# Eight staging buffers for weights and four buffers for finished output tiles, in a graph layer with per-head expert attention

## The chip, the cores and the metric

The kernel runs on one core of a Trainium2 chip. The metric is the device time of one execution, in microseconds (us). The program has one launch, all inputs start in device memory (DRAM), and the output is written there.

## The reference

```python
x = x + _L0_gnn_ref(_layernorm(x), edge_index, W, b)      # x is 1250 x 1024
x = x + _L0_ffn_ref(_layernorm(x)[None], w_q, w_k, w_gate, value_experts, output_experts)[0]

# _L0_gnn_ref: 40000 edges and one loop per node
h = x @ W
out = segment_sum(h[src] * (dinv[src] * dinv[dst])[:, None], dst) + b      # then relu

# _L0_ffn_ref: 8 heads of 64, 8 experts
gates = sigmoid(x @ w_gate)                  # (head, node, expert)
gm = one_hot(argmax(gates)) * gates          # one expert per head and node
values = einsum('bhne,ehdk,bnd->bhnk', gm, value_experts, x)
attn = softmax(causal(q k^T * SCALE))
out = einsum('bhij,bhjk->bhik', attn, values)
out = einsum('bhne,ehkd,bhnk->bhnd', gm, output_experts, out).sum(heads)
```

## The kernel before

The 1250 rows are padded to ten tiles of 128 (`TILES`). The first quarter of the run is the graph part: the edges are counted into a dense matrix by one-hot products in blocks of 32 (`onehot_0` and `onehot_1` are two sets of one-hot tiles, used in turn), then the matrix is multiplied with h. Behind it comes the part with experts, in which the change acts. It works head by head, and float32 products are made of a high and a low part, three matmuls for one (`three`, or `dense` for the products with x).

Weights come in chunks of 128 x 512 floats (256 KB). SyncE (SP) loads a chunk into one of the `RAW` raw buffers (`load_chunks`); ScalarE (ACT) copies its high part into a slot of the ring `ring_hi` (`split_hi`), VectorE (DVE) its low part into `ring_lo` (`split_lo`) and with this frees the raw buffer (semaphore `chunk_lo`). The load of chunk n waits until chunk n - `RAW` is split. The kinds of chunks per head are eight for the values (V, loaded in 256-byte rows by L513), two for queries and keys (QK, L500) and eight for the output experts (O, L493, in two halves). Their order in the raw buffers is V(g+1), QK(g+1), O(g-1), V(g+2), and so on. SP issues in that order too, and one more transfer stands in its queue: `load_sorted`, which brings the attention's rows back from DRAM, sorted by expert (L700).

The loop over g does three things at once:

- `values_and_attention(g)`: TensorE (PE) makes the values of head g+1, ten tiles of 24 matmuls, and between them the attention of head g. DVE finds row maxima (L1948) and picks the expert (L1927, `pick`), ACT makes the exponentials (L1017). In its second half the engines split O(g-1), chunks 0 to 3.
- `output(g-1)`: 17 output tiles (`CAP`) of 128 sorted rows (L1472, L1473), and between them the queries and keys of head g+1. For each tile ACT copies the left half of the result into an output buffer (L1117, `y_part`), DVE the right half (L2041), and GpSimd (POOL) adds the tile's rows to the output in DRAM by an indirect transfer with accumulation (L854, `scatter_y`). In the same loop both split O(g-1), chunks 4 to 7, at j = 0 to 3, and V(g+2), chunks 0 to 3, at j = 8 to 11.
- Behind it come V(g+2), chunks 4 to 7. Their ring slots are those of O(g-1), so they can be split only when the last output tile is multiplied.

Finished output tiles of heads 0 to 5 rotate over `Y_SET` = 6 buffers: two lie over `prob` (the attention's probabilities), three are their own, one lies over `picked`. A buffer is free for tile j when the transfer of tile j - 6 has landed (`y_free`, semaphores `y_out`). As buffers are shared, the second exponential of the next attention waits for the transfers from the two in `prob`, and its first picks for the one in `picked` (`sums_sent`). Heads 6 and 7 (`is_last`) have ten buffers elsewhere, and their output is interleaved with the last attention.

Of the kernel before, what the change touches and what calls it, by code (L numbers as in the profile page):

```python
# [83 lines left out]
RING, RAW = 14, 4  # L84
# [6 lines left out]
Y_SET, Y_LAST = 6, 10  # L91


def is_last(h):

    return h >= HEADS - 2
# [28 lines left out]
def plan_chunks():  # L125

    first, used, raw, free, held = {}, {}, {}, {}, {}
    n, dense = 0, 0
    in_raw = [0] * RAW
    for stage, h in STAGES:  # L130
        first[stage, h] = n
        for k, slot in enumerate(slots_of(stage, h)):
            kind, count = held.get(slot, ("dense", 0))
            if slot >= 16:
                kind, count = "dense", dense
            free[stage, h, k] = {kind: count}
            if stage == "O":
                held[slot] = ("tiles", CAP * (h + 1))
            else:
                dense += 1  # L140
                held[slot] = ("dense", dense)
                used[stage, h, k] = dense
            in_raw[n % RAW] += 2 if stage in ("O", "QK") else 1
            raw[stage, h, k] = n % RAW, in_raw[n % RAW]
            n += 1
    return first, used, raw, free
# [5 lines left out]
def chunk_number(stage, h, k):  # L152

    return CHUNK_FIRST[stage, h] + k
# [19 lines left out]
def build(nc, x, src, dst, gnn_w, gnn_b, w_q, w_k, w_gate, value_experts, output_experts, out):  # L174
    with ExitStack() as ctx:
# [32 lines left out]
        ring_lo = r.put("ring_lo", [P, RING, HALF], F32R)  # L208
        raw = r.put("raw", [P, RAW, HALF], F32)
# [40 lines left out]
        onehot = [onehot_0, r.put("onehot_1", [P, STATIC, SUB, P + KEYS], BF16)]  # L250
        edgeT = at("edgeT", ring_hi_at + 12 * HALF * 4, [P, GROUPS, 2 * SUB], F32)
        assert 4 * GROUPS * 2 * SUB <= 2 * HALF * 4
        pool_src = r.put("pool_src", [P, SUB], F32)
        key_offset = r.put("key_offset", [P, BLOCKS], F32)
# [46 lines left out]
        y_own = [r.put(f"y_own{i}", [P, D], F32) for i in range(3)]  # L301
# [9 lines left out]
        y_set = y_prob + y_own + [at("y_picked", shared_at, [P, D], F32)]  # L311
# [173 lines left out]
        def load_chunks(eng, stage, h, begin=0, end=KT):  # L485

            for k in range(begin, min(end, len(slots_of(stage, h)))):
                slot, _ = CHUNK_RAW[stage, h, k]

                wait(eng, chunk_lo, chunk_number(stage, h, k) - RAW + 1)  # L490
# [36 lines left out]
        def split_hi(act, stage, h, begin=0, end=KT):  # L527

            for k in range(begin, min(end, len(slots_of(stage, h)))):
                slot, times = CHUNK_RAW[stage, h, k]  # L530
# [10 lines left out]
        def split_lo(dve, stage, h, begin=0, end=KT):  # L541

            for k in range(begin, min(end, len(slots_of(stage, h)))):
                slot, _ = CHUNK_RAW[stage, h, k]
# [63 lines left out]
        def y_free(eng, h, j):  # L608

            b = j % y_cycle(h)  # L610
            wait(eng, y_out[b], 16 * y_before(h, j, b))
            if not is_last(h) and j == 5:
                eng.wait_ge(value_done, 10 * (h + 3))
# [33 lines left out]
        def _(sp):  # L647
# [12 lines left out]
            load_chunks(sp, "W0", 0, 0, RAW)  # L660
            load_x(2)
            load_x(3)
            load_chunks(sp, "W0", 0, RAW)
# [221 lines left out]
        def _(act):  # L885
# [63 lines left out]
            split_hi(act, "W0", 0, 2, RAW)  # L949
# [6 lines left out]
            split_hi(act, "W0", 0, RAW)  # L956
            sqrt_of(2, 2)
            h_part(0)
            for b in range(BLOCKS):
# [17 lines left out]
                if b == W1_AT:  # L977
                    split_hi(act, "W1", 0, 0, RAW)
                if b == W1_AT + 1:
                    split_hi(act, "W1", 0, RAW)  # L980
# [29 lines left out]
            def exps(g, i, w):  # L1010
# [4 lines left out]
                if i == 1 and g >= 2:  # L1015
                    sums_sent(act, g - 2, (0, 1))
# [576 lines left out]
        def _(dve):  # L1593
# [183 lines left out]
            for b in range(BLOCKS):  # L1777
# [13 lines left out]
                if b == W1_AT:  # L1791
                    split_lo(dve, "W1", 0, 0, RAW)
                if b == W1_AT + 1:
                    split_lo(dve, "W1", 0, RAW)
# [123 lines left out]
            def pick(g, t):  # L1918
# [4 lines left out]
                if t < 2 and g >= 3:  # L1923
                    sums_sent(dve, g - 3, (5,))
# [186 lines left out]
```

## Time and profile before

| | |
|---|---|
| median of three runs | 1509.48 us (1505.36 to 1515.45) |
| the profiled execution | 1508.11 us, span of the trace 1506.3 us |
| PE busy | 1278.8 us (85%) |
| DVE busy | 971.2 us (64%) |
| ACT busy | 630.8 us (42%) |
| POOL busy | 446.1 us (30%) |

All times are from the start of the span. An engine's idle time matters only where the chain of waits runs through it. PEclk is the granted clock of TensorE as a share of its full speed: 1.0 is 2.4 GHz, 0.5 is 1.2 GHz. "To landing" is the time from an issue of a transfer to the event that it is complete.

### The profile page before, as it was taken

The page shows a single profiled execution, that of the slowest core. Times are in us where ns is not written, and L with a number is a line of the kernel's source. Part 1 is how long each engine was busy: PE and PEld are TensorE (multiplying, and loading weights), DVE is VectorE, ACT ScalarE, POOL GpSimd, SP SyncE. Part 2 cuts the span into 40 slices and gives each one's busy share as a digit, 9 for nine tenths or more (in the row PEclk, how much of TensorE's full clock was granted, in tenths as well). Part 3 has the DMA queues.
Part 4 walks back from the last instruction along what each step waited for, and adds up shares of the span by engine and source line. Part 5 has one row for each costly group of instructions (what it writes and reads, how often), then busy time and mean ns, then how long its engine had stood idle before and what let it go on. Part 6 is the DMA issues. An engine that isn't in the chain of part 4 may idle for free.

```text
span 1506.3 us, 20150 instructions
## 1 busy us (share of the span) xinstructions
PE 1278.8 (85%) x6260; PEld 1009.9 (67%) x6260; DVE 971.2 (64%) x1886; ACT 630.8 (42%) x1171; POOL 446.1 (30%) x528
## 2 busy tenths in 40 slices
PE   5678897997999999998997999799699899946734
PEld 3446665786787777776785787678577777734532
DVE  7677877877366656766774667477466576646633
ACT  5667786113302323344343336234433443444432
POOL 4355664000000003054024206302420540363336
PEclk9799999998999999998998999799899999976857
DMA  7000101231704012075138208412820750475428
GB/s 233 1 1 29 29 2 43 85 120 54 210 35 130 22 35 74 16 131 126 54 60 161 77 14 149 104 58 55 163 80 15 138 144 29 82 158 95 71 76 137
DMA packets 126239, 124.17 MB, mean 82 GB/s; under 512 B 98455, under 2 KB 98455, under 8 KB 124087
## 3 DMA queue, kind: packets, MB, share of 16 engines
q1 hardware_dynamic: 103991, 76.55, 17.5%
q0 software_dynamic: 22144, 46.32, 17.5%
q8 instruction: 55, 0.90, 0.3%
q14 instruction: 49, 0.40, 0.1%
HBM read 62.43 MB, written 90.69 MB: 102 GB/s over the span
## 4 chain that ended last, share of the span: by engine, by line
PE 53%; DVE 12%; DMA 10%; issue 4%; ACT 2%; POOL 1%; POOLq 0%; SPq 0%; DVEq 0%; ACTq 0%
PE bank L635 10%; PE bank L637 10%; PE bank L636 10%; DMA raw<-L_ffn_value_experts_dram 8%; PE bank L1335 5%; PE bank L1472 3%; PE bank L1473 3%; DVE rowstat L1948 2%; PE bank L1209 2%; PE bank L1416 2%; PE bank L1417 2%; DVE v_raw L1931 2%; DVE pT_lo L1973 2%; PE bank L1210 1%; PE bank L1217 1%
## 5 line engine op out<-in xcount | busy, mean ns | idle before, releaser
L635 PE MATMUL bank<-ring_hi,xT_hi 128*128 128x512 f32 x800 | 344.4, 431 | 30.7 <-DVE ring_lo L554 26.7
L637 PE MATMUL bank<-ring_hi,xT_lo 128*128 128x512 f32 x800 | 319.6, 399 | 0.0
L636 PE MATMUL bank<-ring_lo,xT_hi 128*128 128x512 f32 x800 | 319.1, 399 | 0.0
L635 PEld LDWEIGHTS bank<-ring_hi,xT_hi 128*128 128x128 f32 x800 | 155.5, 194 | 61.0 <-DVE ring_lo L554 28.9
L637 PEld LDWEIGHTS bank<-ring_hi,xT_lo 128*128 128x128 f32 x800 | 153.9, 192 | 34.0
L854 POOL DMA_INDIRECT out_dram<-y_prob,tok x36 | 58.5, 1624 | 386.1 <-DVE y_prob L2041 374.0
L636 PEld LDWEIGHTS bank<-ring_lo,xT_hi 128*128 128x128 f32 x800 | 155.3, 194 | 20.1
L1026 ACT ACTIVATE pT_hi<-bank 128x512 fp32r<-128x512 f32 x120 | 71.6, 598 | 203.4 <-PE bank L1217 203.4
L1948 DVE TENSOR_REDUCE rowstat<-bank 128x1 f32<-128x256 f32 (+4 forms) x80 | 76.4, 955 | 109.7 <-PE bank L1420 109.7
L1017 ACT ACTIVATE prob<-bank,rowstat 128x256 f32<-128x256 f32 (+4 forms) x80 | 72.1, 901 | 140.3 <-DVE rowstat L1952 139.9
L1973 DVE TENSOR_TENSOR pT_lo<-bank,pT_hi 128x512 fp32r<-128x512 f32 x120 | 80.3, 685 | 52.7 <-ACT pT_hi L1026 52.7
L539 ACT ACTIVATE ring_hi<-raw 128x512 fp32r<-128x512 f32 x97 | 58.6, 627 | 119.8 <-DMA raw<-L_ffn_value_experts_dram 55.3
L554 DVE TENSOR_TENSOR ring_lo<-raw,ring_hi 128x512 fp32r<-128x512 f32 x89 | 59.4, 689 | 73.3 <-ACT ring_hi L539 72.6
L1680 DVE TENSOR_SCALAR onehot<-iota,now,key_offset 128x320 bf16<-128x320 f16 x320 | 98.3, 371 | 8.1 <-issue 5.7
L854 POOL DMA_INDIRECT out_dram<-y_own,tok x54 | 90.2, 1670 | 20.3 <-issue 10.5
L1931 DVE TENSOR_REDUCE v_raw<-picked 128x64 f32<-128x512 f32 x80 | 86.1, 1076 | 2.7
L830 POOL DMA_INDIRECT o_dram<-o_rows,row_at x80 | 79.5, 993 | 24.5 <-issue 21.0
L1209 PE MATMUL bank<-pT_hi,vv 128*128 128x256 f32 x240 | 69.7, 312 | 19.9 <-DVE pT_lo L1973 19.1
L787 POOL TENSOR_SCALAR dyn<-iota,pool_src 128x128 bf16<-128x128 f16 x92 | 59.6, 658 | 90.7 <-PE bank L1276 88.9
L1254 PE MATMUL bank<-onehot 128*128 128x320 bf16 x320 | 63.8, 312 | 25.5 <-DVE onehot L1680 12.2
L635 PE MATMUL bank<-xT_hi,ring_hi 128*128 128x512 f32 (+3 forms) x216 | 78.8, 365 | 4.7 <-DVE ring_lo L554 4.0
L823 POOL COPY o_rows<-ids 128x10 int32<-128x10 int32 (+2 forms) x9 | 2.7, 301 | 268.9 <-ACT o_rows L1096 268.9
(235 smaller groups left out, 2722.9 us busy)
## 6 DMA issues: line engine op xcount, KB each, us to landing
raw<-L_ffn_value_experts_dram SPq DMA_DIRECT2D x64, 256.0 KB, 6.3
raw<-_ffn_output_experts_dram SPq DMA_DIRECT2D x128, 128.0 KB, 2.8
o_dram<-o_sorted SPq DMA_DIRECT2D x8, 1096.5 KB, 7.9
o_sorted<-o_dram SPq DMA_DIRECT2D x8, 1096.5 KB, 5.3
h<-in_x_dram SPq DMA_DIRECT2D x9, 512.0 KB, 6.0
xres<-in_x_dram SPq DMA_DIRECT2D x9, 512.0 KB, 3.6
out_dram<-xres SPq DMA_DIRECT2D x9, 512.0 KB, 2.6
raw<-in_L_gnn_W_dram SPq DMA_DIRECT2D x16, 256.0 KB, 3.9
```

Of the source, the lines that this page charges most:

```text
L635: return [pe.matmul(acc_ap, w_hi, m_hi_ap, start=start, stop=False), pe.matmul(acc_ap, w_hi, m_lo_ap, start=False, stop=False), pe.matmul( ...
L636: pe.matmul(acc_ap, w_hi, m_lo_ap, start=False, stop=False),
L637: pe.matmul(acc_ap, w_lo, m_hi_ap, start=False, stop=stop)]
L830: pool.indirect_dma_start(o_dram[h][:, :], bass.IndirectOffsetOnAxis(ap=row_at[:, t, h:h + 1], axis=0), rows_of(h)[:, t, :], None).then_in ...
L854: pool.indirect_dma_start(out[:, :], bass.IndirectOffsetOnAxis(ap=tok[:, h % 2, j:j + 1], axis=0), y_tile_of(h, j)[:, :], None, bounds_che ...
L1017: act.activation(prob[:, i % 2, 0:w], bank[:, 2:5, :].rearrange("p b c -> p (b c)")[:, 0:w], ACT.Exp, bias=rowstat[:, 0, i % 2:i % 2 + 1], ...
L1209: pe.matmul(o, vv[:, u, :], pT_hi[:, nj % 2, cols(jj, 2 * P)], start=u == 0, stop=False)
L1335: last = pe.matmul(bank[:, 2 * (t % 2) + n, :], a[:, t % 2, u, :], of[:, u, cols(n, HALF)], start=(begin and u == 0), stop=(end and u == T ...
L1680: return dve.tensor_scalar(to, iota[:, :], of, key_offset[:, b:b + 1], ALU.subtract, ALU.is_equal)
L1931: dve.tensor_reduce(v_raw[:, t, :], mul.rearrange("p e c -> p c e"), AX_X, ALU.add).then_inc(value_done, 1)
L1948: dve.tensor_reduce(rowstat[:, 2, i % 2:i % 2 + 1], bank[:, 2:5, :].rearrange("p b c -> p (b c)")[:, 0:w], AX_X, ALU.max).then_inc(max_don ...
L1973: dve.tensor_tensor(pT_lo[:, n % 2, :], bank[:, 5 + n % 2, :], pT_hi[:, n % 2, :], ALU.subtract).then_inc(pT_lo_done, 1)
```

## The change

The raw buffers for all but the graph part's weights become eight (`RAW` = 8), while those for the graph part stay four (`FEW` = 4). A second set of one-hot tiles (`onehot_1`) lies in the four new ones, which nothing else uses as long as edges are counted. The room is paid with two of the own output buffers, so that `Y_SET` is 4: one own, two over `prob`, one over `picked`. The order over the buffers and the waits on them follow. `load_sorted` stands behind six chunks of O and no longer behind four. No arithmetic is changed.

```diff
-RING, RAW = 14, 4
+RING, RAW, FEW = 14, 8, 4
...
-Y_SET, Y_LAST = 6, 10
+Y_SET, Y_LAST = 4, 10
...
-            in_raw[n % RAW] += 2 if stage in ("O", "QK") else 1
-            raw[stage, h, k] = n % RAW, in_raw[n % RAW]
+            slot = n % (FEW if stage in ("W0", "W1") else RAW)
+            in_raw[slot] += 2 if stage in ("O", "QK") else 1
+            raw[stage, h, k] = slot, in_raw[slot], last[slot]
+            last[slot] = n + 1
...
-        onehot = [onehot_0, r.put("onehot_1", [P, STATIC, SUB, P + KEYS], BF16)]
+        onehot = [onehot_0, at("onehot_1", raw_at + FEW * HALF * 4, [P, STATIC, SUB, P + KEYS], BF16)]
...
-        y_own = [r.put(f"y_own{i}", [P, D], F32) for i in range(3)]
+        y_own = [r.put(f"y_own{i}", [P, D], F32) for i in range(1)]
...
-        y_set = y_prob + y_own + [at("y_picked", shared_at, [P, D], F32)]
+        y_set = y_own + y_prob + [at("y_picked", shared_at, [P, D], F32)]
...
-                slot, _ = CHUNK_RAW[stage, h, k]
-
-                wait(eng, chunk_lo, chunk_number(stage, h, k) - RAW + 1)
+                slot, _, before = CHUNK_RAW[stage, h, k]
+
+                wait(eng, chunk_lo, before)
...
-            if not is_last(h) and j == 5:
+            if not is_last(h) and j == 3:
                 eng.wait_ge(value_done, 10 * (h + 3))
...
-                load_chunks(sp, "O", g - 1, 0, 4)
+                load_chunks(sp, "O", g - 1, 0, 6)
                 load_sorted(g - 1)
-                load_chunks(sp, "O", g - 1, 4)
+                load_chunks(sp, "O", g - 1, 6)
...
-                    sums_sent(act, g - 2, (0, 1))
+                    sums_sent(act, g - 2, (1, 2))
...
-                    sums_sent(dve, g - 3, (5,))
+                    sums_sent(dve, g - 3, (3,))
```

On ACT, in the output of head 1, tiles 2 to 7 (L1117 is the copy of a tile, `y_out` with a number is the wait for the buffer's last transfer, L1110 and L536 to L539 are the splits between them), the kernel before has:

```order
414 L1117 ACTIVATE y_own_120<-bank 128x512 [waits y_out2,y_pe0]
415 L536 ACTIVATE ring_hi<-raw 64x512 [waits chunk_used,raw_in3]
416 L537 ACTIVATE ring_lo<-raw 64x512
417 L1117 ACTIVATE y_own_121<-bank 128x512 [waits y_out3,y_pe0]
418 L536 ACTIVATE ring_hi<-raw 64x512 [waits chunk_used,raw_in0]
419 L537 ACTIVATE ring_lo<-raw 64x512
420 L1117 ACTIVATE y_own_122<-bank 128x512 [waits y_out4,y_pe0]
421 L1110 ACTIVATE s_hi<-bank 128x512 [waits y_pe1,s_pe]
422 L1117 ACTIVATE y_picked<-bank 128x512 [waits value_done,y_out5,y_pe0]
423 L1117 ACTIVATE y_prob_127<-bank 128x512 [waits y_out0,y_pe0]
```

The changed kernel has at the same place (its line numbers are four higher):

```order
414 L1121 ACTIVATE y_prob_126<-bank 128x512 [waits y_out2,y_pe0]
415 L540 ACTIVATE ring_hi<-raw 64x512 [waits chunk_used,raw_in7]
416 L541 ACTIVATE ring_lo<-raw 64x512
417 L1121 ACTIVATE y_picked<-bank 128x512 [waits value_done,y_out3,y_pe0]
418 L540 ACTIVATE ring_hi<-raw 64x512 [waits chunk_used,raw_in0]
419 L541 ACTIVATE ring_lo<-raw 64x512
420 L1121 ACTIVATE y_own_120<-bank 128x512 [waits y_out0,y_pe0]
421 L1114 ACTIVATE s_hi<-bank 128x512 [waits y_pe1,s_pe]
422 L1121 ACTIVATE y_prob_125<-bank 128x512 [waits y_out1,y_pe0]
423 L1121 ACTIVATE y_prob_126<-bank 128x512 [waits y_out2,y_pe0]
```

Nothing is moved here; what is changed is that tile 4 (row 420) now takes the buffer of tile 0 and waits for its transfer, where it had a buffer of its own.

On SP, the queue of loads around `load_sorted` of head 0 (L700, L704), the kernel before has the last chunk ahead of it and the four behind it as:

```order
67 L493 DMA raw_53<-n_L0_ffn_output_experts_dram 64x512 [waits chunk_lo]
68 L493 DMA raw_53<-n_L0_ffn_output_experts_dram 64x512
69 L700 DMA o_sorted_149<-o_dram0 128x2193 [waits rows_out0]
70 L493 DMA raw_53<-n_L0_ffn_output_experts_dram 64x512 [waits chunk_lo]
71 L493 DMA raw_53<-n_L0_ffn_output_experts_dram 64x512
72 L493 DMA raw_53<-n_L0_ffn_output_experts_dram 64x512 [waits chunk_lo]
73 L493 DMA raw_53<-n_L0_ffn_output_experts_dram 64x512
74 L493 DMA raw_53<-n_L0_ffn_output_experts_dram 64x512 [waits chunk_lo]
```

The changed kernel has:

```order
68 L497 DMA raw_53<-n_L0_ffn_output_experts_dram 64x512 [waits chunk_lo]
69 L497 DMA raw_53<-n_L0_ffn_output_experts_dram 64x512
70 L497 DMA raw_53<-n_L0_ffn_output_experts_dram 64x512 [waits chunk_lo]
71 L497 DMA raw_53<-n_L0_ffn_output_experts_dram 64x512
72 L497 DMA raw_53<-n_L0_ffn_output_experts_dram 64x512 [waits chunk_lo]
73 L497 DMA raw_53<-n_L0_ffn_output_experts_dram 64x512
74 L704 DMA o_sorted_147<-o_dram0 128x2193 [waits rows_out0]
75 L497 DMA raw_53<-n_L0_ffn_output_experts_dram 64x512 [waits chunk_lo]
```

Two more chunks of O (four transfers) stand ahead of the sorted rows; the waits named `chunk_lo` are now for the chunk eight places back.

## Rows read from the trace of the kernel before

**Rows 1.** The page: busy time of the engines, and the granted clock in 40 slices

```profile
PE 1278.8 (85%) x6260; PEld 1009.9 (67%) x6260; DVE 971.2 (64%) x1886; ACT 630.8 (42%) x1171; POOL 446.1 (30%) x528
...
PEclk9799999998999999998998999799899999976857
```

**Rows 2.** Chain of waits in order of time: start us, us, what; longest weight loads

```profile
657.83 25.07 DMA raw<-L_ffn_value_experts_dram
...
797.97 23.59 DMA raw<-L_ffn_value_experts_dram
...
930.12 22.68 DMA raw<-L_ffn_value_experts_dram
...
1062.22 24.16 DMA raw<-L_ffn_value_experts_dram
...
1183.40 21.90 DMA raw<-L_ffn_value_experts_dram
```

**Rows 3.** Waits of PE from 560 to 1350: us in total, times, longest

```profile
PE bank L635 <- DVE ring_lo L554: 26.7, 5, 10.2
PE bank L1472 <- DVE y_prob L2041: 15.4, 2, 9.3
...
PE bank L1416 <- DVE y_own L2041: 6.8, 1, 6.8
```

**Rows 4.** Windows with a low clock: length, PE, PEld, DVE, ACT, POOL busy, PEclk, DMA share

```profile
684.00:692.00 8.00, 6.79 (x18) 5.11 (x19) 7.74 (x11) 7.17 (x12) 5.37 (x4) 0.57 0.84 152
817.00:832.00 15.00, 10.66 (x38) 8.92 (x39) 4.33 (x10) 3.89 (x7) 1.29 (x3) 0.54 0.42 102
950.00:964.00 14.00, 11.42 (x38) 9.49 (x39) 4.29 (x11) 3.69 (x6) 2.04 (x3) 0.50 0.42 106
1082.00:1097.00 15.00, 9.19 (x33) 8.23 (x34) 3.25 (x9) 3.69 (x6) 1.46 (x3) 0.50 0.38 94
1205.00:1214.00 9.00, 6.39 (x16) 4.75 (x17) 7.79 (x10) 7.85 (x12) 4.97 (x4) 0.62 0.72 137
```

**Rows 5.** Timeline of SP: start, us, queue, line, count; V(4), all eight, then four

```profile
911.82 38.61 SPq L513 DMA_DIRECT2D raw<-L_ffn_value_experts_dram  x8
...
928.04 22.39 SPq L513 DMA_DIRECT2D raw<-L_ffn_value_experts_dram  x4
```

**Rows 6.** L513 from 929 to 931: one V chunk's time to landing

```profile
DMA to landing us min/median/max: 22.7/22.7/22.7
```

**Rows 7.** Timeline of PE, first matmul of chunk 4 [idle before, releaser]

```profile
950.54 0.80 PE L635 MATMUL bank<-ring_hi,xT_hi 128*128 128x512 f32 x1 [5.77 <-DVE ring_lo L554]
```

**Rows 8.** Windows of attention and of output, columns as in rows 4

```profile
830.00:905.00 75.00, 72.99 (x380) 59.56 (x379) 49.95 (x88) 25.70 (x49) 10.33 (x12) 0.99 0.15 46
...
908.00:947.00 39.00, 34.83 (x167) 27.70 (x165) 27.94 (x40) 22.50 (x36) 28.14 (x17) 1.00 0.94 168
```

**Rows 9.** L854 (scatters), time to landing: 905 to 912, 905 to 950, 1170 to 1212

```profile
DMA to landing us min/median/max: 6.2/6.2/6.2
...
DMA to landing us min/median/max: 6.2/7.9/10.2
...
DMA to landing us min/median/max: 6.2/9.7/10.9
```

**Rows 10.** Timelines of POOL and DVE: first scatter of head 2, its last copies

```profile
910.27 1.61 POOL L854 DMA_INDIRECT out_dram<-y_prob,tok  x1 [58.94 <-DVE y_prob L2041]
...
938.98 1.49 DVE L2023 TENSOR_TENSOR kl_st<-bank,kh_st 64x1280 fp32r<-64x1280 f32 x1
...
941.85 0.68 DVE L2041 COPY y_own<-bank 128x512 f32<-128x512 f32 x1
```

**Rows 11.** Timeline of ACT: second exponential of head 3's attention

```profile
964.06 0.48 ACT L1017 ACTIVATE prob<-bank,rowstat 128x256 f32<-128x256 f32 x1 [2.74 <-DVE rowstat L1952]
```

**Rows 12.** Chain of waits behind the output of head 5

```profile
1347.19 7.17 DMA raw<-_ffn_output_experts_dram
```

**Rows 13.** Transfer queues from 905 to 955: packets, MB, share of 16 engines

```profile
q1 hardware_dynamic: 9371, 2.36, 21.7%
```

More of the change, by code:

```diff
@@ L128, in plan_chunks @@
     n, dense = 0, 0
-    in_raw = [0] * RAW
+    in_raw, last = [0] * RAW, [0] * RAW
     for stage, h in STAGES:
@@ L208, in build @@
         ring_lo = r.put("ring_lo", [P, RING, HALF], F32R)
+        raw_at = r.next
         raw = r.put("raw", [P, RAW, HALF], F32)
@@ L249, in build @@
         a_end = r.next
-        onehot = [onehot_0, r.put("onehot_1", [P, STATIC, SUB, P + KEYS], BF16)]
+        onehot = [onehot_0, at("onehot_1", raw_at + FEW * HALF * 4, [P, STATIC, SUB, P + KEYS], BF16)]
+        assert 2 * STATIC * SUB * (P + KEYS) <= (RAW - FEW) * HALF * 4
         edgeT = at("edgeT", ring_hi_at + 12 * HALF * 4, [P, GROUPS, 2 * SUB], F32)
-        assert 4 * GROUPS * 2 * SUB <= 2 * HALF * 4
+        assert 4 * (GROUPS * 2 * SUB + BLOCKS) <= 2 * HALF * 4
         pool_src = r.put("pool_src", [P, SUB], F32)
-        key_offset = r.put("key_offset", [P, BLOCKS], F32)
+        key_offset = at("key_offset", ring_hi_at + 12 * HALF * 4 + 4 * GROUPS * 2 * SUB, [P, BLOCKS], F32)
         table_row = r.put("table_row", [1, BLOCKS], I32)
@@ L529, in split_hi @@
             for k in range(begin, min(end, len(slots_of(stage, h)))):
-                slot, times = CHUNK_RAW[stage, h, k]
+                slot, times, _ = CHUNK_RAW[stage, h, k]
                 wait(act, raw_in[slot], times * 16)
@@ L543, in split_lo @@
             for k in range(begin, min(end, len(slots_of(stage, h)))):
-                slot, _ = CHUNK_RAW[stage, h, k]
+                slot, _, _ = CHUNK_RAW[stage, h, k]
                 if stage == "O":
@@ L659, in _ @@
                 sp.dma_start(to[FULL_ROWS:ROWS, 0:REST], of[FULL_ROWS * ROW:E].rearrange("(g q) -> g q", g=1)).then_inc(edges_in, 16)
-            load_chunks(sp, "W0", 0, 0, RAW)
+            load_chunks(sp, "W0", 0, 0, FEW)
             load_x(2)
             load_x(3)
-            load_chunks(sp, "W0", 0, RAW)
+            load_chunks(sp, "W0", 0, FEW)
             for t in range(4, TILES):
@@ L948, in _ @@
             normalise_part(1)
-            split_hi(act, "W0", 0, 2, RAW)
+            split_hi(act, "W0", 0, 2, FEW)
             xT_hi_part(0, 0)
@@ L955, in _ @@
             last.then_inc(turned_act, 1)
-            split_hi(act, "W0", 0, RAW)
+            split_hi(act, "W0", 0, FEW)
             sqrt_of(2, 2)
@@ L977, in _ @@
                 if b == W1_AT:
-                    split_hi(act, "W1", 0, 0, RAW)
+                    split_hi(act, "W1", 0, 0, FEW)
                 if b == W1_AT + 1:
-                    split_hi(act, "W1", 0, RAW)
+                    split_hi(act, "W1", 0, FEW)
             for u in units_done(BLOCKS - 1):
@@ L1791, in _ @@
                 if b == W1_AT:
-                    split_lo(dve, "W1", 0, 0, RAW)
+                    split_lo(dve, "W1", 0, 0, FEW)
                 if b == W1_AT + 1:
-                    split_lo(dve, "W1", 0, RAW)
+                    split_lo(dve, "W1", 0, FEW)
             sums_of(TILES - 1)
```

## The prediction

> **What bounds the kernel now.** The page comes first: PE is busy 85% of the span, the others far less, and the granted clock is near full but for dips [rows 1]. So PE's stream sets the time, and what can be won is where it stands still or runs at a low clock. The chain of waits in order of time shows where in the part with experts it leaves the engines for long: five times for 22 to 25 us, each time on a load of value chunks, once per head from head 0's output to head 4's [rows 2]. These lengths are not stalls, since PE works beside the transfer for most of them. How long it stands still is in its waits: from 560 to 1350 it waits 26.7 us for the low part of a value chunk (outputs of heads 1 to 3) and 15.4 us for the copy of an output tile (once in the output of head 0 and once in that of head 4) [rows 3]. The second kind is the same cause in another place: there DVE and ACT split V chunks 0 to 3 between the tiles, a split waits for its load, and the copy queued behind it on the same engine is late.
>
> The mechanism, at head 2's output: chunks 0 to 3 of V(4) are issued from 911.82 on, as O's splits free raw buffers, but chunks 4 to 7 only from 928.04 on, when chunks 0 and so on are split [rows 5]. One of them then needs 22.7 us to land [rows 6], as the 16 transfer engines are 94% busy there, against 15% in the attention before [rows 8]. PE stands still for 5.77 us before the first of them, and 2.0 us more before the next [rows 7]. Behind the gap PE runs at 1.2 GHz: of 14 us it is granted 0.50, and it works for 11.42 us of them [rows 4].
>
> **What the change takes away.** Three terms, made against the profiled execution's 1508.1 us (the median of the runs is 1.4 us above it).
>
> 1. With eight buffers a V chunk waits for the O chunk eight places back. V chunks 0 to 3 follow O chunks 0 to 3, split in the attention where the transfer engines are 15% busy; V chunks 4 to 7 follow O chunks 4 to 7, which is when chunks 0 to 3 are issued now, 911.8 and on, and not 928. PE reaches them at about 944. Even with 22.7 us to landing they are there at about 941. So both kinds of wait go: 26.7 + 15.4 = 42.1 us.
>
> 2. The low clock that follows these gaps goes too. In a stretch at granted clock c, busy time b would be b x c at full clock, so it gives back b x (1 - c): 6.79 x 0.43 = 2.9, 10.66 x 0.46 = 4.9, 11.42 x 0.50 = 5.7, 9.19 x 0.50 = 4.6, 6.39 x 0.38 = 2.4; sum 20.5 us [rows 4]. The gap ahead of it is what the clock fell after; with shorter gaps in the output (in the window with 34.83 of 39 us busy it stayed 1.00 [rows 8]) I take it as staying up.
>
> 3. The queue of SP: two O chunks more ahead of the sorted rows. Their buffers are freed by V(g+1), split before the attention begins, and the sorted rows wait for POOL's transfers into it, so this costs nothing. O chunks 6 and 7 and all V chunks stand behind the sorted rows now; they are first needed by the fourth stage of splits and in the output, tens of us later. What hides the reuse of `onehot_1`: the graph part keeps its four buffers and its order, so I cost it at 0.
>
> Gross: 62.6 us.
>
> **What it costs.** Tile j's copy now waits for the landing of tile j - 4. In head 2's output the first scatter is issued at 910.27 and lands 6.2 us later, at 916.5 [rows 9, 10]. From there a buffer goes round with period L + 1.0: L from issue to landing, 0.7 for the copy, 0.3 until POOL issues. Tile 16 is in the same buffer as tiles 0, 4, 8 and 12, so its copy begins at 916.5 + 3 x (L + 1.0), ends 0.7 later, and I add 2.0 us for work that DVE does in order between the copies and can no longer do while it waits (the halves of q and k are 1.49 us each [rows 10]; an estimate). Before, that copy ended at 942.5 [rows 10]. So the output becomes longer by 3 x (L + 1.0) - 23.3:
>
> - L = 7: 0.7 us. L = 7.9, this output's median [rows 9]: 3.4. L = 9.7, the highest median of an output [rows 9]: 8.8.
>
> The nearest row is that of this output with V chunks loading all the time. Half of those go into the attention, but the loads of QK and two of O take the place of the later ones, and four tiles in flight wait less for each other than six. On the other side head 4 has a higher median [rows 9]. I take L = 8.3: 4.6 us per output, for five outputs 23 us.
>
> Head 5's output has no V chunks to load, but POOL scatters attention rows between its tiles, and PE already waits there 6.8 us for the last copy [rows 3]. That copy then waits for tile 12's landing instead of tile 10's, two issues later, about 5 us. Against it, chunks 4 to 7 of head 6's O are loaded before that output ends and not behind it, where the chain has 7.17 us of this load [rows 12]; a part lies beside splits, so I give back 2.5. Net cost 2.5 us, bounds 0 and 6.
>
> What else waits for scatters: the second exponential of the next attention (now for tiles 13 and 14) and the picks (for tile 15). Before, that exponential starts 21.5 us after the last copy [rows 10, 11]; without the stall (7.8 us) and with the 5.7 us of term 2 given back I reckon 8 us, less what the copies are late by. Tile 14's transfer is issued near the last copy's time and needs 8.3. So it is just covered or nearly so; if not, each us of delay costs one per head. The wait for `picked` at tile 3 instead of 5 is for picks that DVE has made before the output begins: nothing.
>
> Sum: 1508.1 - 62.6 + 23 + 2.5 = 1471.0 us.
>
> **The rivals.**
>
> *Landings stay long* (L = 9.2). For it speaks that 9.7 is seen in head 4's output [rows 9], and that each queue keeps work all through the output. Length per output 3 x 10.2 - 23.3 = 7.3, for five 36.5, and 4 in head 5's: 1508.1 - 62.6 + 40.5 = 1486 us. Against it: in this stretch six chunks with 256-byte rows (V 4 to 7, QK) take the place of eight, and the two of O are half done when it ends.
>
> The Trainium skill, in "DMA: Bandwidth & Descriptors", section on queues, rings and completion order, says that each transfer engine takes turns between the queues that have work, packet by packet. By that rule a scatter is slowed as long as any load is queued, however few bytes; the trace agrees in so far as the scatter's median is above its 6.2 us when alone with the first load [rows 9].
>
> *The transfer engines are the limit, not the buffers.* They are 94% busy in the output [rows 8]. If the output must wait for all that is queued there, only the moved part is won. Eight chunks take from 911.8 to about 953 with the scatters; they take 21.7% of the engines' time from 905 to 955 [rows 13], which is 10.9 us, so four of them 5.4 us. Then 5 x 5.4 = 27 us are won, the clock still falls, and the head 5 cost stays: 1508.1 - 27 + 2.5 = 1484 us. Against it: PE needs only the V chunks by 944, not the scatters.
>
> *Four output buffers become the bound* (the other side). If L exceeds about 11.6, the length per output is 3 x 12.6 - 23.3 = 14.5, five make 72.5, and the kernel is slower by 1%: 1508.1 - 62.6 + 72.5 + 5 = 1523 us. It decides in the outputs, on ACT and DVE, at the wait for the transfer four tiles back. At L = 10.4 to 11.6 it is a draw. Against it: no output's median is above 9.7, and the longest single landing in this output is 10.2 [rows 9].
>
> *The change does not do what it says*: the V chunks are split only after the output anyway, so the first splits stay in the way of PE. This is about 1 to 2 us per head of ACT and DVE before chunk 4, inside the 4.6.
>
> **How the numbers follow.** Forecast (1450 to 1480): 0.58. Landings stay long: 0.19. Transfer engines the limit: 0.09. Draw: 0.09. Slower: 0.05. A difference of 1% (15 us) is about what a measurement of this kernel can tell from no change. The first three are faster by more, 0.86; same 0.09; slower 0.05. The low end is L = 7 with nothing lost in head 5's output, 1508.1 - 62.6 + 5 x 0.7 = 1449; the high end takes in the second and third cases and stops at 1491.
>
> **What would show it.** In the profile after: PE's wait for L635's `ring_lo` between heads gone or below 2 us each, and the granted clock near 1.00 in the first 15 us of each attention. V chunks 0 to 3 issued in the attention. A new line in the waits, ACT and DVE copies (y tiles) waiting for scatters, tens of us in total, and the stretch of 17 tiles 3 to 6 us longer than now. The time to landing of the scatters near 8.3 us; above 10 the third rival holds. If the clock stays low though the gaps are gone, term 2 was wrong (1491). If ACT's second exponential waits for a scatter, the cover was too thin. The graph part ends where it did.

## The result and the profile after

The changed kernel takes 1495.92 us (median, 1492.82 to 1497.45) against 1509.87 us of the kernel before (1505.36 to 1515.45): ratio 0.990, 95% interval 0.987 to 0.993. It is faster by 1%, and the interval is clear of no change; 2.5% was forecast, and the time lies outside the range. The profiled execution took 1492.82 us, 15.3 us less than the profiled one before.

The page has PE busier and the granted clock with the same dips; [rows 1] answer to these:

```profile
PE 1282.5 (86%) x6259; PEld 1005.8 (67%) x6260; DVE 972.0 (65%) x1886; ACT 628.9 (42%) x1171; POOL 441.3 (30%) x528
...
PEclk9899999998999999998998999899899899966857
```

The waits of PE from 560 to 1340 answer to [rows 3] (us in total, times, longest):

```profile
PE bank L1476 <- DVE y_prob L2045: 19.5, 12, 4.8
PE bank L1476 <- DVE y_own L2045: 14.7, 7, 4.7
...
PE bank L1420 <- DVE y_own L2045: 4.1, 1, 4.1
...
PE bank L639 <- DVE y_picked L2045: 1.7, 3, 0.8
```

The wait for `ring_lo` at the value product, 26.7 us before, is gone from the list. In its place stands a wait for an old neighbour: PE's next output tile waits for the copy of an earlier one, 19 times, 16 of them in heads 0 to 4. The two long ones of before, 9.3 us in head 0's output and 6.1 in head 4's, are gone as well, but in these two outputs short waits for copies add up to 5.7 and 5.9 us. What the copies wait for is in the waits of ACT and DVE, same stretch. Before, the two lines of `y_prob` were not there, and those of `y_own` were 16.0 and 9.1 us:

```profile
ACT y_prob L1121 <- DMA out_dram<-y_prob,tok: 61.2, 30, 5.0
...
ACT y_own L1121 <- DMA out_dram<-y_own,tok: 41.7, 18, 5.3
...
DVE y_prob L2045 <- DMA out_dram<-y_prob,tok: 37.2, 28, 4.6
...
DVE y_own L2045 <- DMA out_dram<-y_own,tok: 30.9, 17, 5.2
```

The loads did what the change says. (In the loop's count the value chunks loaded in head 2's output are V(5), and the attention behind it is head 4's; the rows call them V(4) and head 3's.) On SP's queue, chunks 4 to 7 are issued 1.5 us after head 2's first scatter, not 17.8 us after it [rows 5, 10], and land in 4.8 to 6.2 us instead of 22.7 [rows 6]:

```profile
903.39 6.86 SPq L517 DMA_DIRECT2D raw<-L_ffn_value_experts_dram  x4
...
DMA to landing us min/median/max: 4.8/5.9/6.2
```

**One buffer, tile by tile.** POOL's issues of the scatters from `y_own` in head 2's output, the first four of its five (start, us, [idle before, releaser]), and the time to landing of that output's 17 scatters, which answers to [rows 9]:

```profile
901.84 1.61 POOL L858 DMA_INDIRECT out_dram<-y_own,tok  x1 [59.29 <-DVE y_own L2045]
...
911.20 1.55 POOL L858 DMA_INDIRECT out_dram<-y_own,tok  x1 [0.30 <-issue]
...
920.71 1.55 POOL L858 DMA_INDIRECT out_dram<-y_own,tok  x1 [0.91 <-DVE y_own L2045]
...
930.92 1.55 POOL L858 DMA_INDIRECT out_dram<-y_own,tok  x1 [2.22 <-DVE y_own L2045]
...
DMA to landing us min/median/max: 6.0/7.6/9.4
```

DVE's copies into the same buffer, each begun when the transfer four tiles back has landed:

```profile
919.18 0.69 DVE L2045 COPY y_own<-bank 128x512 f32<-128x512 f32 x1 [1.79 <-DMA out_dram<-y_own,tok]
...
929.39 0.69 DVE L2045 COPY y_own<-bank 128x512 f32<-128x512 f32 x1 [2.12 <-DMA out_dram<-y_own,tok]
...
939.25 0.69 DVE L2045 COPY y_own<-bank 128x512 f32<-128x512 f32 x1 [1.10 <-DMA out_dram<-y_own,tok]
```

From copy to copy 10.2 and 9.9 us pass. From the start of a copy to the issue of its scatter it is 1.53 us both times (919.18 to 920.71, 929.39 to 930.92), not 1.0, and the landing takes 8 to 9 us more. The last copy begins 37.4 us after the first scatter; before it was 31.6 us [rows 10].

**The clock.** The same stretch in windows of 5 us (length, PE, PEld, DVE, ACT, POOL busy, PEclk, DMA share, GB/s); it answers to the third of [rows 4]:

```profile
925.00:930.00 5.00, 2.77 (x14) 1.94 (x13) 2.00 (x3) 1.74 (x4) 3.23 (x2) 1.00 1.10 185
930.00:935.00 5.00, 3.26 (x8) 1.84 (x8) 3.10 (x5) 3.53 (x5) 3.10 (x2) 0.68 1.05 229
935.00:940.00 5.00, 4.43 (x10) 3.07 (x11) 3.78 (x5) 2.52 (x5) 2.92 (x2) 0.50 0.99 169
940.00:945.00 5.00, 5.00 (x25) 4.14 (x23) 3.72 (x9) 2.61 (x6) 2.01 (x2) 0.80 0.75 169
```

PE stands still for 2.23 us of the first window; the clock falls within the second (0.68), is 1.2 GHz all through the third (0.50), and is back at 2.4 GHz before the fourth ends (0.80). The largest single pause is 2.6 us:

```profile
930.42 0.49 PE L1476 MATMUL bank<-ring_hi,s_hi 128*128 x1 [2.64 <-DVE y_own L2045]
```

So the low clock has moved: before it lay behind the output, in the attention, in heads 1 to 3 (in heads 0 and 4 it lay in the output already, [rows 4]); now it begins in the output's last third.

**Where the time went.** Taken from first scatter to first scatter, the periods of heads 0 to 4 were 127.9, 132.2, 132.1, 133.4 and 124.7 us and are now 128.1, 124.8, 125.2, 126.3 and 126.9. Those of heads 5 and 6, 68.3 and 98.4, are now 73.4 and 98.2. Heads 1 to 3, which held the `ring_lo` waits, win 21.4 us together; heads 0 and 4 lose 2.4; heads 5 and 6 lose 4.9; the stretch ahead of head 0's first scatter wins 1.2. That is the 15.3 us.

In the 68 us from 4 us ahead of each first scatter, summed over heads 0 to 4, PE's idle time fell from 53.6 to 32.4 us. The loss by the clock, busy time times one minus the granted clock as in the prediction, but in windows of 2 us, was 20.5 us and is 21.3. The idle time was won; of the clock nothing.

### The profile page after: what moved, and what is told of

It reads as the page before. It is cut to its first block, busy times and chain, and to the rows that moved or that the text cites. A ratio compares the mean times of both kernels' runs of the same rounds, so it can differ in the third digit from the quotient of the medians.

```text
span 1491.0 us, 20143 instructions
## 1 busy us (share of the span) xinstructions
PE 1282.5 (86%) x6259; PEld 1005.8 (67%) x6260; DVE 972.0 (65%) x1886; ACT 628.9 (42%) x1171; POOL 441.3 (30%) x528
## 3 DMA queue, kind: packets, MB, share of 16 engines
q0 software_dynamic: 22144, 46.32, 17.8%
## 4 chain that ended last, share of the span: by engine, by line
PE 50%; DVE 12%; DMA 9%; issue 6%; POOL 3%; ACT 2%; POOLq 0%; DVEq 0%; SPq 0%; ACTq 0%
PE bank L639 10%; PE bank L641 10%; PE bank L640 10%; PE bank L1339 5%; DMA out_dram<-y_own,tok 3%; DMA out_dram<-y_prob,tok 3%; POOL out_dram L858 3%; DVE rowstat L1952 2%; PE bank L1213 2%; DMA out_dram<-y_picked,tok 2%; PE bank L1476 2%; PE bank L1420 2%; PE bank L1421 2%; DVE v_raw L1935 2%; DVE pT_lo L1977 2%
## 5 line engine op out<-in xcount | busy, mean ns | idle before, releaser
L639 PEld LDWEIGHTS bank<-ring_hi,xT_hi 128*128 128x128 f32 x800 | 155.9, 195 | 31.6 <-issue 7.5
L858 POOL DMA_INDIRECT out_dram<-y_own,tok x30 | 48.4, 1612 | 373.2 <-DVE y_own L2045 365.8
L1030 ACT ACTIVATE pT_hi<-bank 128x512 fp32r<-128x512 f32 x120 | 71.6, 598 | 203.0 <-PE bank L1221 203.0
L858 POOL DMA_INDIRECT out_dram<-y_prob,tok x48 | 78.8, 1642 | 50.8 <-DVE y_prob L2045 35.3
L834 POOL DMA_INDIRECT o_dram<-o_rows,row_at x80 | 78.5, 982 | 24.5 <-issue 21.3
L1476 PE MATMUL bank<-ring_hi,s_hi 128*128 x102 | 48.7, 478 | 43.0 <-DVE y_prob L2045 19.5
L640 PE MATMUL bank<-xT_lo,ring_hi 128*128 128x512 f32 (+3 forms) x216 | 77.2, 357 | 0.0
```

The source lines that it names most:

```text
L639: return [pe.matmul(acc_ap, w_hi, m_hi_ap, start=start, stop=False), pe.matmul(acc_ap, w_hi, m_lo_ap, start=False, stop=False), pe.matmul( ...
L640: pe.matmul(acc_ap, w_hi, m_lo_ap, start=False, stop=False),
L834: pool.indirect_dma_start(o_dram[h][:, :], bass.IndirectOffsetOnAxis(ap=row_at[:, t, h:h + 1], axis=0), rows_of(h)[:, t, :], None).then_in ...
L858: pool.indirect_dma_start(out[:, :], bass.IndirectOffsetOnAxis(ap=tok[:, h % 2, j:j + 1], axis=0), y_tile_of(h, j)[:, :], None, bounds_che ...
L1476: pe.matmul(bank[:, b + i, :], high[:, G % 2, j % JOBS, :], of, start=True, stop=False)
```

## The experiments

Ratios are to the kernel before, which ran on the same chip each time. "Five periods" is the sum for heads 0 to 4, "clock" the loss just defined, "heads 5, 6" the time from head 5's first scatter to head 7's. These last three columns are each read from one profiled execution, which took between 3 us less and 4 us more than its kernel's median ("four in flight" 7 us more), so a difference of 2 or 3 us in them shows little by itself.

| kernel | median us | ratio [95%] | five periods | clock | heads 5, 6 |
|---|---|---|---|---|---|
| before | 1509.9 | 1 | 650.2 | 20.5 | 166.7 |
| changed | 1495.9 | 0.990 [0.987, 0.993] | 631.3 | 21.3 | 171.6 |
| four tile buffers only | 1497.4 | 0.992 [0.990, 0.995] | 634.9 | 17.9 | 170.0 |
| PE kept busy | 1488.2 | 0.986 [0.982, 0.989] | 624.5 | 0.0 | 173.2 |
| loads held | 1480.3 | 0.981 [0.977, 0.984] | 617.9 | 8.4 | 173.3 |
| nine places | 1464.7 | 0.971 [0.968, 0.974] | 606.3 | 4.7 | 167.4 |
| nine places, four raw | 1504.8 | 0.997 [0.995, 0.999] | 646.5 | 20.8 | 171.6 |
| nine places, loads held | 1462.1 | 0.969 [0.966, 0.972] | 604.3 | 3.3 | 164.4 |
| four in flight | 1509.3 | 1.000 [0.997, 1.003] | 657.9 | 27.1 | 166.9 |
| busy and held | 1480.6 | 0.980 [0.976, 0.984] | 618.9 | 1.7 | 172.8 |
| seven places (early) | 1485.4 | 0.985 [0.983, 0.987] | 625.0 | 18.4 | 175.8 |
| six places (late) | 1477.6 | 0.981 [0.979, 0.983] | 616.9 | 8.6 | 168.8 |
| sorted load last | 1495.7 | 0.993 [0.991, 0.995] | 631.5 | 21.1 | 174.6 |
| head 5's last tiles | 1488.7 | 0.986 [0.982, 0.991] | 631.1 | 20.7 | 169.2 |

### Half of the change alone: four tile buffers, four raw buffers

```diff
-RING, RAW, FEW = 14, 8, 4
+RING, RAW = 14, 4
```

The one-hot store and the queue of SP are as before too.

> The kernel before with Y_SET = 4 (one own buffer, two over the probabilities, one over picked) and its four raw buffers. Theory R (a round of the four buffers sets the output's pace): the outputs of heads 0 and 4 become about 5 to 6 us longer, that of head 5 about 5; in heads 1 to 3 the longer output hides behind the load of the value chunks, which is there anyway, 0 to 2 us each. Sum 15 to 20 us, 1525 to 1530 us. Theory D (the 16 transfer engines are the limit in the output): fewer scatters in flight only wait less for each other, the chunks come a little earlier, and only head 5 costs: within 5 us of before.

1497.35 us: the half that was to be only a price gives 0.8% by itself, as much as the whole change within the intervals. Neither theory has that: one gave 1525 to 1530 us, the other the time of before within 5 us. PE's waits from 560 to 1340:

```profile
PE bank L1472 <- DVE y_prob L2041: 19.1, 13, 4.0
PE bank L1472 <- DVE y_own L2041: 15.8, 7, 4.6
...
PE bank L635 <- DVE ring_lo L554: 3.0, 3, 2.1
```

The wait for `ring_lo` falls from 26.7 to 3.0 us although no load is issued earlier. In head 2's output the last V chunk is split 45.6 us after the first scatter, before 45.1 us; the output has become longer (39.2 us from first to last scatter for 33.9) and ends nearer to that chunk. A second thing helps: chunk 5 lands 13.1 us after its issue, where it needed 22.7 before. How much each of the two is worth was not separated. Either way 42.1 us of waits and 23 us of lengthening were not independent terms: without the change of the raw buffers the lengthening lies in the very time in which PE would wait for the chunks.

### Does a smaller number of scatters in flight explain that?

The kernel before, with six buffers, but POOL issues scatter j only when scatter j - 4 has landed:

```diff
+                if j >= 4 and h < HEADS - 3:
+                    b = (j - 4) % Y_SET
+                    pool.wait_ge(y_out[b], 16 * y_before(h, j - 4 + 1, b))
```

> The kernel before (four raw, six tile buffers), but GpSimd issues the scatter of tile j only when that of tile j - 4 has landed, in heads 0 to 4. Theory F (in the run with four tile buffers alone the time fell because at most four scatters stand in the transfer queues, so that a value chunk lands after 8 to 14 us and not 22): chunks land earlier here too, PE waits for ring_lo fall from 26.7 to under 8 us, and the time is 1490 to 1500. Theory P (it fell because the copies wait, and not the transfers): landings of chunks stay near 20 us and the time at 1505 to 1512.

1509.27 us, no difference. PE's waits from 560 to 1350, and the time to landing of the V chunks issued between 930 and 940:

```profile
PE bank L635 <- DVE ring_lo L554: 34.9, 7, 7.6
...
DMA to landing us min/median/max: 15.1/22.7/23.0
```

The V chunks land as late as before [rows 6]. So it takes more than a limit of four scatters in flight to make the chunks land sooner or to make the kernel faster: where it helped, the copies too, and with them PE, had to wait ahead of the gap. Why chunk 5 landed sooner there (13.1 us, here 23.0), with the scatters spread over 39.2 us and not 37.0 as here, stays open.

### What the low clock costs: PE kept busy

Small matmuls that nothing reads, into a bank that is free, behind tiles 9, 10, 11, 13, 14 and 15 of each output (48 in all).

```diff
+                    if j >= 9 and j % JOBS and not is_last(g):
+                        pe.wait_ge(s_lo_done, WORDS * g + j // JOBS + 2)
+                        for _ in range(12 if j > 12 else 4):
+                            pe.matmul(bank[:, 4, 2 * P:4 * P], ident_b[:, :], causal[:, 0, :], start=True, stop=True,
+                                      skip_group_check=True)
```

> The changed kernel with added matmuls on TensorE that nothing reads (128x256 bf16 into the free half of the bank of the sorted rows): 4 behind each tile 9, 10, 11 and 12 behind each of tiles 13, 14, 15, in the outputs of heads 0 to 5. Theory C (the low clock of 20.5 us was not won because waits for output buffers lower it again in the last third of the output): the granted clock stays at 1.00 or falls later, PE waits are shorter by the added work, and the time falls by 5 to 20 us, to 1476 to 1490. Against it: if the clock costs nothing while the buffers set the pace, the time stays at 1495, or rises by what the added matmuls push back.

1488.22 us, 7.7 below the changed kernel. Head 2's output in one window of 60 us, first of this kernel, then of the changed one:

```profile
897.00:957.00 60.00, 57.15 (x305) 46.18 (x305) 41.41 (x69) 30.60 (x53) 36.45 (x27) 1.00 0.74 148
```

```profile
898.00:958.00 60.00, 54.43 (x249) 42.86 (x250) 40.00 (x67) 29.01 (x50) 35.34 (x26) 0.91 0.75 147
```

The clock stays at 2.4 GHz in all five outputs, and the five periods fall by 6.8 us, not by the 21.3 that the loss counts. From first to last scatter the five outputs take as long as in the changed kernel (200.9 us in both): as long as the tile buffers set the pace, a faster PE only waits longer for them. What is won lies behind the last scatters, 423.6 us for 430.4. The 6.8 is net of whatever the added matmuls cost; with the stretches unchanged, nothing of that shows.

### What the landings cost: QK and O held until the output is over

```diff
+                wait(sp, y_pe[1], CAP * (g - 1))
```

ahead of the loads of QK(g+1), and so of all behind them, on SP.

> The changed kernel; SyncE waits with the chunks of QK and all behind them until the last tile of the output is multiplied, so that no load is issued from about tile 8 of an output to its end. Theory L (those loads lengthen the scatters' landings, up to 11 us in heads 0 and 3): landings of tiles 9 to 12 fall to about 7.5 us, outputs are 3 to 6 us shorter, 1470 to 1485 us. Theory R alone (landings are what four scatters in flight make of them): landings stay within 0.5 us, and so does the time, 1493 to 1498.

1480.25 us. In head 2's output the median to landing is 7.2 us for 7.6:

```profile
DMA to landing us min/median/max: 5.9/7.2/9.3
```

Over the five outputs the medians are 7.0 to 7.3 (7.4 to 8.0 in the changed kernel), and in heads 0 and 3 the longest landing falls from 11.1 and 11.0 us to 8.9 and 8.6. From first to last scatter an output is 2.0 us shorter on average (38.2, 40.2), 10.1 us over five; three rounds of some 0.6 us in five outputs would be 9. The five periods fall by 13.4, so 3.3 more lie behind the last scatters, where the clock was low for a shorter time (its loss fell by 12.9). The Trainium skill says in "DMA: Bandwidth & Descriptors", section on queues, rings and completion order, that a transfer engine takes turns between the queues with work, packet by packet. The trace agrees as far as that a scatter lands sooner when the loads' queue is empty; but the whole of it is 0.6 us of 7.8.

Both edits together:

> The changed kernel with both the added matmuls on TensorE in the last third of the outputs and the held loads. Theories C and L add up if they are separate (7.7 and 15.7 us when alone): 1471 to 1474 us, the granted clock 1.00 through heads 0 to 4. If held loads won because shorter waits keep the clock up, they overlap: 1476 to 1480 us.

1480.56 us: no more than the held loads alone. The two gains overlap: from the kernel with the clock held up (624.5 us in five periods) the held loads take 5.6 more (618.9) and not 13.4. Not all of the difference is the clock. Beside the held loads alone, the added matmuls shorten what lies behind the last scatters by 1.9 us (425.2 for 427.1) and lengthen the stretches by 2.9 (193.7 for 190.8); there they may be in the way, which no run separates.

### More places for finished tiles

Five more places over rows that lie idle: three over the stages of q and k for tiles 4 to 6, two over the sorted rows for tiles 13 and 14.

```diff
-Y_SET, Y_LAST = 4, 10
+Y_SET, Y_LAST = 9, 10
+Y_ORDER = [1, 2, 0, 3, 4, 5, 6, 1, 2, 0, 3, 1, 2, 7, 8, 0, 3]
```

With eight raw buffers:

> The changed kernel with eight raw buffers, and nine places for output tiles at no cost of memory: besides the four, three over the places of q and k (free from the last score row to the end of the next q and k) for tiles 4, 5 and 6, and two over the sorted rows (free from tile 12 on) for tiles 13 and 14; in head 5 those two lie in unused ring slots. Theory R: no tile but 11 and 12 waits for a buffer, outputs take 32 to 34 us as before instead of 38 to 41, and the clock stays up, since PE doesn't wait: 1508 - 62.6 and some us, so 1446 to 1460. Theory D: the transfers are the limit, the scatters' landings grow to 10 us and more and PE waits for them elsewhere: 1485 to 1495.

1464.65 us, between the two theories (1446 to 1460, 1485 to 1495). The copies still wait for some transfers, and PE for them: 16.4 us in all, 10 times, for the copy into a `y_prob`, where theory R had almost no such wait. Head 2's output in one window of 60 us has PE busy for 2.2 us more and the clock at 0.97:

```profile
890.00:950.00 60.00, 56.58 (x271) 44.54 (x269) 42.86 (x73) 30.45 (x54) 37.65 (x27) 0.97 0.74 148
```

With four raw buffers:

> The nine places for output tiles, but four raw buffers and the load order of before. Fills the table: 4 raw and 6 tiles 1508, 8 and 4 1496, 4 and 4 1497, 8 and nine places 1465. Theory W (the late weights cost 42 us of waits and 20 of low clock as soon as the tiles don't hold the output back): 1500 to 1512 us, value chunks landing after 15 to 22 us, PE waits for ring_lo again 6 to 10 us in heads 1 to 3. Theory T (the places alone are what helps, raw buffers are nearly worthless, as the pair 1496 and 1497 suggests): 1465 to 1475 us.

1504.81 us, and the wait for the value chunks is back:

```profile
PE bank L650 <- DVE ring_lo L565: 21.4, 6, 6.5
```

With four tile buffers the eight raw ones are worth nothing that can be told (0.990 and 0.992); with nine places they are worth 2.6% (0.971 and 0.997). They are two waits of which the later one shows.

With the loads held as well:

> Nine places, eight raw buffers, and SyncE holds QK and all behind it until the output is multiplied. Theory L (these loads lengthen landings in the last third of an output): the scatters' median falls from 8.4 to 9.2 to about 7.5 us, the remaining 2 to 4 us of PE waits per output shrink by half: 1452 to 1460 us. Without an effect of the loads: 1463 to 1467.

1462.06 us, the lowest median here, but the intervals (0.966 to 0.972, 0.968 to 0.974) do not tell it from nine places alone. With more places the held loads are worth nothing that can be told.

### Which tiles the places are worth it for

The nine places in two parts: three for tiles 4 to 6 (seven places), or two for tiles 13 and 14 (six places).

```diff
-Y_ORDER = [1, 2, 0, 3, 4, 5, 6, 1, 2, 0, 3, 1, 2, 7, 8, 0, 3]
+Y_ORDER = [0, 1, 2, 3, 4, 5, 6, 0, 3, 1, 2, 0, 3, 1, 2, 0, 3]
```

> Eight raw buffers and seven places for finished tiles: the three more lie over the q and k stages and serve tiles 4 to 6 alone; none lie over the sorted rows, so tiles 13 and 14 go through the four y_* buffers again, each a distance of four behind. This asks where in an output a place is worth most. Theory T (the wait in the last third of an output is what lowers the clock and costs): about half of the gain of nine places is kept, 1475 to 1487 us, and the granted clock falls in the last third of the outputs of heads 1 to 3 as in the changed kernel. Theory S (only the number of scatters that wait counts, three of the five extra places are kept): three fifths of the 31 us between the changed kernel and nine places, so 1474 to 1480 us, with a clock loss near that of nine places (about 5 to 10 us over five outputs).

```diff
-Y_ORDER = [1, 2, 0, 3, 4, 5, 6, 1, 2, 0, 3, 1, 2, 7, 8, 0, 3]
+Y_ORDER = [1, 2, 0, 3, 1, 2, 0, 3, 1, 2, 0, 3, 1, 7, 8, 0, 3]
```

> Eight raw buffers and six places: only the two over the sorted rows (tiles 13 and 14), the first tiles of an output go through the four y_* buffers as in the changed kernel. Theory T: the last third is freed, the clock stays at 1.00 longer (loss over five outputs about 8 to 12 us rather than 21), time 1472 to 1482 us, below that of seven places. Theory S: two fifths of 31 us, about 1480 to 1487 us, above that of seven places.

Three early places give 1485.38 us, two late ones 1477.62: theory S had them the other way round and falls. Head 2's output, the low stretch in windows of 5 us, first with the early places, then with the late ones:

```profile
925.00:930.00 5.00, 2.38 (x9) 1.35 (x9) 3.33 (x4) 3.53 (x5) 3.09 (x2) 1.00 0.78 142
930.00:935.00 5.00, 4.00 (x11) 2.92 (x11) 3.18 (x4) 2.07 (x4) 3.09 (x2) 0.62 1.05 215
935.00:940.00 5.00, 5.00 (x22) 4.06 (x21) 3.59 (x9) 2.47 (x6) 1.86 (x1) 0.69 0.80 190
```

```profile
925.00:930.00 5.00, 3.06 (x11) 1.94 (x12) 4.62 (x6) 4.93 (x7) 3.09 (x2) 1.00 1.02 225
930.00:935.00 5.00, 3.43 (x10) 2.44 (x9) 3.29 (x6) 2.92 (x6) 3.19 (x3) 0.68 1.03 179
935.00:940.00 5.00, 5.00 (x33) 4.39 (x33) 3.09 (x8) 1.41 (x4) 1.45 (x1) 0.98 0.84 207
```

PE's idle time is the same in both, 30.6 and 30.9 us over five outputs. The clock's loss is 18.4 and 8.6: with late places the output is through soon after the clock has fallen, and the attention has full work; with early ones the waits go on. With late places the five periods are 14.4 us shorter than in the changed kernel, 11.9 of it from first to last scatter (189.0 us for 200.9) and 2.5 behind; with early ones 6.3 us, 6.1 of it (194.8) in the stretches. How much of that is the shorter wait and how much the clock was not separated: the places end the waits, and the clock follows.

### The queue of SP, undone

```diff
-                load_chunks(sp, "O", g - 1, 0, 6)
+                load_chunks(sp, "O", g - 1, 0, 4)
...
-                load_chunks(sp, "O", g - 1, 6)
+                load_chunks(sp, "O", g - 1, 4)
```

> The changed kernel with one thing undone: on SyncE's queue the four loads of sorted rows stand behind the first four O chunks again, as before. If the order on that queue is worth nothing (the prediction's term of 0), 1492 to 1499 us and the same waits of TensorE. If the earlier O chunks were needed ahead, it is 3 us or more below the changed kernel; if the sorted rows were needed early, 3 us or more above, with a wait of the one-hot or of the sorted matmuls at the start of the last stage.

1495.73 us against 1495.92, five periods 631.5 against 631.3: the order is worth nothing that can be told, as costed.

### Head 5's last tiles

The changed kernel, with two more places for tiles 13 and 14 in head 5's output alone.

```diff
+Y_ORDER = [0, 1, 2, 3, 0, 1, 2, 3, 0, 1, 2, 3, 0, 7, 8, 1, 3]
...
+    return j % Y_LAST if is_last(h) else Y_ORDER[j] if h == HEADS - 3 else j % 4
```

> The changed kernel with two more places in the output of head 5 alone (tiles 13 and 14 go into two of the ten buffers that heads 6 and 7 have, which are idle then); heads 0 to 4 keep four buffers. The question is the head 5 term, costed at 2.5 us and measured at 4.9 (171.6 us from its first scatter to the next head's, 166.7 before). Theory W (that output is long since its last tiles wait for scatters four back): the stretch comes to 167 to 169 us, as in the two kernels with places for tiles 13 and 14 (167.4 and 168.8, against 175.8 with places for tiles 4 to 6), and the time is 3 to 5 us below the changed kernel, 1491 to 1493 us. Theory N (it varies by itself by some us from kernel to kernel, 170.0 to 175.8 in the others): no difference that can be told, 1495 to 1497 us and a stretch of 170 to 174 us. The periods of heads 0 to 4 stay within 1 us of the changed kernel's by both.

1488.73 us, below the range of theory W; the ratio's interval, 0.982 to 0.991, is too wide to tell 3 us. The time that the expectation calls "from its first scatter to the next head's" runs to head 7's and holds head 6's period as well: 169.2 us for 171.6. Head 5's own is 70.1 us, in the changed kernel 73.4, before 68.3. The attention behind that output shows it better. Its first matmul in the changed kernel, after two waits for copies:

```profile
1325.81 0.79 PE L1476 MATMUL bank<-ring_hi,s_hi 128*128 x1 [4.78 <-DVE y_prob L2045]
...
1332.01 0.55 PE L1420 MATMUL bank<-kh_st,q_st 128*128 128x256 f32 x1 [4.13 <-DVE y_own L2045]
```

and in this one:

```profile
1329.65 0.55 PE L1436 MATMUL bank<-kh_st,q_st 128*128 128x256 f32 x1 [7.35 <-DVE y_picked L2063]
```

Counted from the first scatter of head 5 it comes after 44.5 us in the kernel before, 51.7 in the changed one, 48.4 here. So the last tiles' waits are 3.3 us, somewhat under half of the 7.2; of the 5.0 us that head 5's own period has grown by they are two thirds. What speaks for theory N is mostly head 6's period: in the five kernels with eight raw buffers and four tile buffers in head 5's output, head 6's is 98.2 to 99.9 us and head 5's 73.3 to 74.9, all above the 70.1 here (with four of each, head 5's is 71.2).

## Why the prediction was wrong

The prediction's parts, set beside what was measured. Each period is divided at the last scatter: "stretch" is from first to last scatter, "behind" from there to the next head's first. "Reckoned" is before, less terms 1 and 2, plus 4.6 us per output, each put where its rows lie; "clock kept up" is the kernel with the added matmuls; the low windows of heads 0 and 4 [rows 4] lie ahead of the last scatters, at 693.3 and 1215.7.

| us over heads 0 to 4 | before | reckoned | clock kept up | changed |
|---|---|---|---|---|
| stretch, heads 0 and 4 | 83.1 | 71.6 | 82.0 | 82.1 |
| stretch, heads 1 to 3 | 101.7 | 115.5 | 118.9 | 118.8 |
| behind, all five | 465.4 | 423.5 | 423.6 | 430.4 |
| sum | 650.2 | 610.6 | 624.5 | 631.3 |

- **Term 1, the waits go (42.1 us): right for 26.7, wrong for 15.4. This is the step that failed by the largest amount.** The `ring_lo` waits of heads 1 to 3 are gone, and V chunks 4 to 7 are issued at the output's start. In heads 0 and 4 the sum took the 15.4 us of waits and their low clock as won, and then added the cost of four buffers as if the two lay one behind the other. They lie in the same stretch: it should have shrunk by 11.5 us and shrank by 1.0. The other kernels show why. The stretches of heads 0 and 4 take 83.1 us before, 82.0 with four buffers alone, 79.2 with nine places and four raw buffers, 82.1 in the changed kernel, and 73.7 only with eight raw buffers and nine places. The late load and the round of four buffers are two limits, and the longer one shows. That is 10.4 us of the miss.
- **Term 2, "I take it as staying up" (20.5 us): this step failed too.** 21.3 us of loss stand in the trace after. The argument was a window of 39 us with 34.83 busy at 1.00 [rows 8], an average in which no run of waits stood late in the output; the change makes such a run. The text itself named this case, at 1491; the profiled execution took 1492.8. But the kernel with the clock kept up shows that the fallen clock is only 6.8 us of the five periods, all of it behind the last scatters, so this step alone does not make the miss.
- **The length per output (4.6 us): mis-sized in heads 1 to 3.** It is 5.7 us there on average, 3.4 us more over three. L = 8.3 was right (from issue to the next copy 8.0, 8.7 and 8.3 us in the rows of `y_own` above; medians of 7.4 to 8.0 over the outputs). The hand-over was not: 1.5 us from the copy's start to the issue, where 1.0 was put for copy and issue. The first scatter of head 2 lands after 6.4 us; from there to the last copy it is 31.0 us, where 3 x 9.3 + 2.0 = 29.9 was reckoned.
- **Head 5 (2.5 us): mis-sized, 4.9.** The attention begins 7.2 us later in place of about 5; what was given back is the difference, 2.3, near the 2.5 reckoned, but no run shows it by itself.
- **The cover of the second exponential: right.** No exponential of ACT waits for a transfer in the trace after, and with the clock kept up the time behind the last scatters is the reckoned one.
- **Term 3 and the reuse of the one-hot store (0): right.** The undone queue shows the first, and the graph part ends within about a microsecond of where it did (first scatter at 649.0, 650.2 before).

In sum, against the profiled 1492.8: 1471.0 + 10.4 (heads 0 and 4) + 6.8 (clock) + 3.4 (length in heads 1 to 3) + 2.4 (head 5) - 1.2 (the start) = 1492.8. The split rests on one profiled execution of each kernel.

The rivals: *Landings stay long* gives 1486, nearest to the result, but for a reason that isn't there, as L was as in the forecast. *The transfer engines are the limit* falls for the V chunks, which land in 6 us. *Four output buffers become the bound* was right in its mechanism (it is what PE now waits for) and wrong in the point from which it decides: it binds at L = 8, and at that point costs a large part of the gain, not more. Half the change alone says why it does not make the kernel slower: a late load and a late copy overlap.

## What to carry to other kernels

Two waits in one stretch are alternatives, not a sum: price the new one with the old one gone, and expect neither edit to be worth its own time alone (eight raw buffers beside four tile buffers 0.990 for 0.992 without them, nine places with four raw buffers 0.997, nine places with eight 0.971). Count a buffer's round from landing to landing, with all hand-overs and the issues of its neighbours, and look where in the stage the last rounds lie: places for the last tiles were worth more than a larger number for the first. An average window at full clock does not show that the clock survives a run of waits; put them at a price of either level.

## What the runs showed of the hardware

- The granted clock fell to 1.2 GHz behind a run of pauses of which the longest was 2.6 us, in a stretch where PE was busy for 2.77 of 5 us and 3.26 of the next 5; it was back at 2.4 GHz in the window from 940, in which PE was busy throughout. Before, behind a pause of 5.8 us, it was 0.50 from 950 to 964, where PE was busy for 11.42 of 14 us [rows 4].
- A loss by the clock is not time lost: 21.3 us of it were worth 6.8, as the rest lay where PE would have waited.
- Held loads shortened a scatter's landing only from 7.8 to 7.1 us (mean of the five outputs' medians), but took the longest ones from 11 to below 9 in two outputs.
